# Graph aggregation on 8 cores: adj laid out in DRAM in blocks of 512 KB, with contiguous runs of 4 KB

## The edit

The host lays out the rows as 64 blocks of 128 x 1,024 floats (512 KB) and the columns, load by load, as blocks of 128 x 1,024 floats or, for the small last loads, of 128 x the length of the load. A load of 1 MB reads two such blocks, so that each contiguous run is 4 KB; the destination in the ring is the same. The columns of a tile are cut into 2,048, 2,048, 2,048 and 1,024 in place of four times 1,792, and those of the last tile into 2,048, 2,048, 1,024, 640, 512, 384, 288 and 224.

```diff
--- before.py
+++ after.py
@@ -45,10 +45,12 @@
 H_SCALE = 2.0 ** 10
 ONE_FP8 = 0x3C
 
-DEG_CHUNK = OTHERS // 4
-
-DEG_PARTS = [[DEG_CHUNK] * 4] * (TILES - 1) + [[DEG_CHUNK] + [1536, 1216, 896, 640, 480, 352, 256]]
+PIECE = 1024
+DEG_CHUNK = 2 * PIECE
+
+DEG_PARTS = [[DEG_CHUNK] * 3 + [PIECE]] * (TILES - 1) + [[DEG_CHUNK] * 2 + [PIECE, 640, 512, 384, 288, 224]]
 assert all(sum(parts) == OTHERS for parts in DEG_PARTS)
+assert all(length % PIECE == 0 or length < PIECE for parts in DEG_PARTS for length in parts)
 SUMS = 1 + max(len(parts) for parts in DEG_PARTS)
 
 X_SLOTS = 3
@@ -80,8 +82,8 @@
 def build_program():
     nc = bass.Bass("TRN2", target_bir_lowering=False)
     x = nc.dram_tensor("x", [BATCHES, P, BATCH * F], FP32, kind="ExternalInput").ap()
-    rows = nc.dram_tensor("rows", [ROW_CHUNKS, P, ROW_GROUPS * R], FP32, kind="ExternalInput").ap()
-    cols = nc.dram_tensor("cols", [TILES, P, OTHERS], FP32, kind="ExternalInput").ap()
+    rows = nc.dram_tensor("rows", [GROUPS, P, R], FP32, kind="ExternalInput").ap()
+    cols = nc.dram_tensor("cols", [TILES * P * OTHERS], FP32, kind="ExternalInput").ap()
     w = nc.dram_tensor("w", [P, FH * F], FP32, kind="ExternalInput").ap()
     b = nc.dram_tensor("b", [1, F], FP32, kind="ExternalInput").ap()
     out = nc.dram_tensor("out", [TILES, P, F], FP32, kind="ExternalOutput").ap()
@@ -160,6 +162,15 @@
         s_final = sem("tile_final")
         s_out = sem("out_stored")
 
+        def rows_at(chunk):
+            g = chunk * ROW_GROUPS
+            return rows[g:g + ROW_GROUPS].rearrange("g p r -> p g r")
+
+        def cols_at(t, first, length):
+            start = P * (t * OTHERS + first)
+            width = min(length, PIECE)
+            return cols[start:start + P * length].rearrange("(q p w) -> p q w", p=P, w=width)
+
         def x_at(batch):
             if batch < OWN_BATCHES:
                 return x_own[:, batch * BATCH:(batch + 1) * BATCH, :]
@@ -205,11 +216,12 @@
 
                     sp.wait_ge(s_adj_used, n - SLOTS + 1)
                 if load[0] == "row":
-                    sp.dma_start(adj_ring[:, n % SLOTS, 0:ROW_GROUPS * R], rows[load[1]]).then_inc(s_adj[n % SLOTS], 16)
+                    sp.dma_start(adj_ring[:, n % SLOTS, 0:ROW_GROUPS * R].rearrange("p (g r) -> p g r", r=R),
+                                 rows_at(load[1])).then_inc(s_adj[n % SLOTS], 16)
                 else:
                     _, t, _, first, length = load
-                    sp.dma_start(adj_ring[:, n % SLOTS, 0:length], cols[t, :, first:first + length])\
-                      .then_inc(s_adj[n % SLOTS], 16)
+                    sp.dma_start(adj_ring[:, n % SLOTS, 0:length].rearrange("p (q w) -> p q w", w=min(length, PIECE)),
+                                 cols_at(t, first, length)).then_inc(s_adj[n % SLOTS], 16)
                 n += 1
 
             stores = ((0, TILES - 2), (TILES - 2, TILES - 1), (TILES - 1, TILES))
@@ -482,9 +494,17 @@
             return np.concatenate([a[first:], a[:first]])
 
         x_c = rolled(x).reshape(BATCHES, BATCH, P, F).transpose(0, 2, 1, 3).reshape(BATCHES, P, BATCH * F)
-        rows_c = rolled(adj[first:end].T).reshape(ROW_CHUNKS, ROW_GROUPS, P, R).transpose(0, 2, 1, 3)\
-            .reshape(ROW_CHUNKS, P, ROW_GROUPS * R)
-        cols_c = rolled(adj[:, first:end])[R:].T.reshape(TILES, P, OTHERS)
+        rows_c = rolled(adj[first:end].T).reshape(GROUPS, P, R)
+        cols_t = rolled(adj[:, first:end])[R:].T.reshape(TILES, P, OTHERS)
+        blocks = []
+        for t, parts in enumerate(DEG_PARTS):
+            at = 0
+            for length in parts:
+                width = min(length, PIECE)
+                block = cols_t[t, :, at:at + length].reshape(P, length // width, width).transpose(1, 0, 2)
+                blocks.append(block.reshape(-1))
+                at += length
+        cols_c = np.concatenate(blocks)
         in_maps.append({"x": np.ascontiguousarray(x_c), "rows": np.ascontiguousarray(rows_c),
                         "cols": np.ascontiguousarray(cols_c), "w": w, "b": b})
     nc = build_program()
```

## The computation

```python
h = relu(layernorm(x))                  # x: 8192 x 256
A = (adj != 0)                          # adj: 8192 x 8192, float32
hidden = h @ W + b                      # W: 256 x 256
deg = sum(A, axis=0)                    # over the rows: one count per column of adj
out = x + (A @ hidden) / deg[:, None]
```

## Baseline

| What | Value |
| --- | --- |
| Time, median of 3 runs (lowest, highest) | 231.26 us (231.17, 231.89) |
| Profiled execution: span of the slowest core | 226.8 us |
| Spans of the 8 cores | 224.7 to 226.8 us |
| TensorE, VectorE, ScalarE, GpSimd busy | 68%, 73%, 29%, 16% |
| DMA queue of the loads, share of 16 engines | 95.5% |
| Read from HBM, mean rate over the span | 71.57 MB, 320 GB/s |
| In the chain that ended last: DMA, VectorE, ScalarE | 70%, 11%, 4% |

### Its profile

One profiled execution on the slowest core, in us unless ns is written; L12 is line 12 of the kernel. 1 busy time (PEld: TensorE's weight loads), 2 busy tenths in 40 slices (PEclk: granted clock), 3 DMA queues, 4 the chain that ended last, 5 costly groups with the idle time before them and its releaser, 6 DMA issues.

```text
span 226.8 us, 2498 instructions; the slowest of 8 cores (224.7 to 226.8 us)
## 1 busy us (share of the span) xinstructions
PE 155.1 (68%) x688; PEld 73.1 (32%) x688; DVE 166.4 (73%) x344; ACT 66.1 (29%) x119; POOL 37.2 (16%) x23
## 2 busy tenths in 40 slices
PE   0027999999999999999799699899959600000000
PEld 0002444444444443444344244344348500000000
DVE  0379888877876685587876569747587777799785
ACT  0274446353562551515325053250040000000000
POOL 1012530330303313043032122303000000000000
PEclk9999999999999999999999999999979975555555
DMA  5999999999999999999999999999999999999981
GB/s 127 285 329 349 320 318 370 315 337 331 334 340 335 327 333 337 338 305 350 358 319 329 351 326 343 338 325 330 338 332 343 331 339 341 346 338 336 331 296 62
DMA packets 13327, 72.77 MB, mean 321 GB/s; under 512 B 1409, under 2 KB 2818, under 8 KB 9218
## 3 DMA queue, kind: packets, MB, share of 16 engines
q1 hardware_dynamic: 13168, 72.36, 95.5%
q10 hardware_dynamic: 146, 0.26, 0.5%
HBM read 71.57 MB, written 1.05 MB: 320 GB/s over the span
## 4 chain that ended last, share of the span: by engine, by line
DMA 70%; issue 12%; DVE 11%; ACT 4%; SPq 1%; DVEq 1%; ACTq 0%
DMA adj_ring<-rows 42%; DMA adj_ring<-cols 28%; ACT h_full L249 4%; DVE flags L353 3%; DVE veps L316 2%; DVE newt L324 1%; DVE mask L339 1%; SPq L201 1%; DVE x_own L378 1%; DVE mv L313 1%; DVE stats L306 1%; DVE rstd L329 0%; DVE newt L327 0%; SPq L208 0%; DVE shift L332 0%
## 5 line engine op out<-in xcount | busy, mean ns | idle before, releaser
L353 DVE TENSOR_SCALAR_CACHE_REDUCE flags<-adj_ring 128x1792 uint8<-128x1792 f32 (+7 forms) x36 | 64.8, 1810 | 15.7 <-DMA adj_ring<-cols 15.0
L448 PE MATMUL ps_z<-mask,h_hi 128*128 128x512 fp8e5 x256 | 67.4, 387 | 1.2 <-POOL h_lo L230 1.2
L448 PE MATMUL ps_z<-mask,h_lo 128*128 128x512 fp8e5 x256 | 67.0, 385 | 0.0
L339 DVE TENSOR_SCALAR mask<-adj_ring 128x2048 uint8<-128x2048 f32 x32 | 46.3, 1447 | 23.9 <-DMA adj_ring<-rows 23.8
L230 POOL TENSOR_TENSOR h_lo<-h_full,h_hi 128x1024 f16<-128x1024 f32 x16 | 36.4, 2276 | 117.3 <-ACT h_hi L260 117.3
L437 PE MATMUL ps_count<-mask,ones 128*128 128x512 fp8e5 x128 | 33.7, 386 | 19.8 <-DVE mask L339 19.8
L249 ACT ACTIVATE h_full<-x_ring,shift,rstd 128x256 f32<-128x256 f32 x56 | 29.1, 590 | 24.1 <-DVE shift L332 24.1
L448 PEld LDWEIGHTS ps_z<-mask,h_hi 128*128 128x128 f16 x256 | 25.2, 99 | 33.2 <-issue 4.3
L448 PEld LDWEIGHTS ps_z<-mask,h_lo 128*128 128x128 f16 x256 | 25.4, 99 | 31.5 <-issue 2.2
L437 PEld LDWEIGHTS ps_count<-mask,ones 128*128 128x128 f16 x128 | 12.3, 98 | 35.9 <-issue 22.2
L306 DVE BATCH_NORM_STATS2 stats<-x_ring 128x6 f32<-128x256 f32 x56 | 19.6, 413 | 0.0
(11 more groups left out here) (25 smaller groups left out, 41.5 us busy)
## 6 DMA issues: line engine op xcount, KB each, us to landing
adj_ring<-rows SPq DMA_DIRECT2D x32, 1024.0 KB, 21.5
adj_ring<-cols SPq DMA_DIRECT2D x29, 896.0 KB, 17.3
x_ring<-x SPq DMA_DIRECT2D x14, 512.0 KB, 17.2
x_own<-x SPq DMA_DIRECT2D x2, 512.0 KB, 7.2
adj_ring<-cols SPq DMA_DIRECT2D x1, 768.0 KB, 16.4
out<-x_own SPq DMA_DIRECT2D x1, 768.0 KB, 6.5
adj_ring<-cols SPq DMA_DIRECT2D x1, 608.0 KB, 15.3
adj_ring<-cols SPq DMA_DIRECT2D x1, 448.0 KB, 13.4
```

Source lines behind the costliest of these rows:

```text
L339: nc.vector.tensor_scalar(mask[:, g:g + ROW_GROUPS, :].rearrange("p g r -> p (g r)"), adj_ring[:, n % SLOTS, 0:ROW_GROUPS * R], 0.0, float ...
L353: nc.vector.tensor_scalar(flags[:, i % 2, 0:length], adj_ring[:, n % SLOTS, 0:length], 0.0, None, ALU.not_equal, ALU.add, accum_out=deg_pa ...
L448: last = nc.tensor.matmul(ps_z[fh][ih][:, :], h_part[:, h_slot(g), fh * P:(fh + 1) * P], moving(g, ih), start=(g == 0 and h_part is h_hi), ...
```

## Timing with the edit

The kernel now needs 2.1% more time.

The changed kernel took 236.05 us (235.95 to 236.18), the kernel before 231.43 us (231.17 to 231.89). The ratio is 1.0206, with a 95% interval from 1.0183 to 1.0229: slower by 4.6 us.

The account below looks back on a forecast made before the run. The prediction took the DMA transfers to bound the kernel: 231.3 us, less 2.1 for a denser reading order, plus 0.2 at the tail, gave 229.4 us, between 224.5 and 235.5.

Parts of the forecast that it names:

- The transfers bound the kernel: From 30 to 215 us the DMA share is 1.00; only the read rate and the last few loads can move the end.
- Some 7,040 packets more: In the loads of adj: 4,096 more packets for the rows and some 2,944 for the columns, with the same bytes.
- The rate does not follow the packet: Row and column stages, at 335 and 337 GB/s, were read as nearly level, so memory shared by the cores is the limit.
- A denser reading order gains 1%: Over 215 us of full transfers, reading contiguous 512 KB blocks was put at 2.1 us gained, an estimate.
- 0.2 us lost at the end through the new cut: Tail behind the 640-column load: one more count and about 320 more columns, while that load lands 0.5 us earlier.
- The strongest way to the other side: Both stages: some 25 ns per packet, 7,040 over 16 engines adding 11 us, giving 242 us; slower had chance 0.33.
- The estimate of 222 us: Whole kernel at 351 GB/s per core, from the skill's 702 GB/s for two cores; no run showed it yet.

## Review

### Why the prediction was wrong

The main cause is a fixed cost of each packet on its DMA engine: 9 ns beside the bytes. The change made 7,040 packets more, and 7,040 x 9 ns over 16 engines is 4.0 us of the 4.6 us by which the kernel became slower. With 4 KB runs kept, but the two halves of a partition side by side in DRAM again, the kernel was still 2.3% slower than before; with the column loads cut as in the change, but runs of up to 8 KB, it was 0.3% slower. Those two kernels differ by the same 7,040 packets, and by 4.41 us (233.87 and 229.46 us on one chip).

- *The transfers bound the kernel.* Right. In the changed kernel the DMA engines were at least 97% busy in every stretch from 30 to 215 us, and the end moved with the last loads: in the two traces, which lie 7.8 us apart, the last column load landed at 221.3 us before and at 228.9 us after.
- *Some 7,040 packets more.* Right: 13,327 packets before, 20,367 after.
- *The rate does not follow the packet, since 335 and 337 GB/s in the row and column stages are nearly level, so the shared memory is the limit.* This is the step that failed. The two stages have mean packets of 6.88 and 7.28 KB (the column stage was not of 7 KB packets alone, as the prediction read it: 331 of its packets had 8 KB or more). At 9 ns a packet their rates must differ by 0.15%, or 0.5 GB/s, where stretches of one stage already differ by 10 GB/s (329 to 339). The comparison could not see the cost that it was to rule out. The packet durations of the trace before could: 159, 272 and 309 ns for 4,096, 7,168 and 8,192 bytes are most common, which is 0.0366 ns a byte and 9 ns besides. Packets also take longer than that: such stalls make 43.6 of the 212.4 us of each engine before. The shared memory may be behind them, which no run shows. They did not follow the packet size: with runs of 8, 4 and 2 KB on one chip they made 42.9, 43.1 and 43.2 us. The fixed part comes on top of them.
- *A denser reading order gains 1%, or 2.1 us.* Nothing of it was seen. With the same 4 KB packets, the kernel with a partition's halves side by side took 1.0231 (1.0191 to 1.0271) and the one with blocks 1.0206 (1.0183 to 1.0229) times the kernel before, and these intervals overlap.
- *0.2 us lost at the end through the new cut.* The right sign; the size is not settled. With the new cut and 8 KB runs, the kernel took 229.46 us against 228.81, a loss of about 0.6 us (ratio 1.0004 to 1.0050, so 0.1 to 1.1 us), and its column loads also lay in another order in DRAM.
- *The strongest way to the other side: 25 ns for each packet, 242 us.* The mechanism was the right one, its size nearly three times too large, since it came from the same two rates. It stood as the other side, not as the forecast.
- *The estimate of 222 us, at 351 GB/s for a core.* It did not come true. With 4 KB runs one core got 324 to 331 GB/s in the two stages. The Trainium skill, "DMA: Bandwidth & Descriptors", section "iDMA fabric", has about 702 GB/s for two cores that both stream 1 MiB loads with 4 KiB rows, which is 351 for each; for this kernel, with all eight cores at work, the measurement decides.

The Trainium skill, "DMA: Bandwidth & Descriptors", section "Why small descriptors are slow (HBM only)", names a fixed cost of about three cycles for each packet; with the 850 MHz that the same page gives for the fabric, that is an estimated 3.5 ns. The traces agree that there is a fixed cost and put it at 9 ns; what it consists of they do not show. By the page's figure 7,040 packets would be an estimated 1.6 us; by the traces they are 4.0 us, and the measurement decides.

### What to carry to other kernels

When the DMA engines are busy all the time, as here at 97% and more, what each packet costs them is time of the kernel (7,040 packets more, at 9 ns over 16 engines, are 4.0 us, and 4.41 us were measured). So read the packet durations by size: two sizes give the cost of a byte and the cost of a packet. Longer contiguous runs then win as long as they cut the number of packets (here 2 KB, 4 KB and 8 KB runs took 243.99, 233.87 and 229.46 us on one chip), and how the 4 KB runs are ordered in DRAM made no difference that these runs could tell (1.0231 and 1.0206 times the kernel before). Before two nearly equal rates are read as "no effect", work out how far apart the effect would put them.

### What was not expected of the hardware

The SyncE instruction that issues a load of rows became longer with the number of its packets. These lines are its durations (shortest, median, longest, in ns), first for the kernel before, then the changed kernel's loads of columns and of rows, then the kernel with 4 KB runs and a partition's halves side by side, and last the one with 2 KB runs:

```profile
L208 SPq DMA_DIRECT2D adj_ring<-rows x32: 327/534/1142, 2.0 to 130.4; - x32
```
```profile
L223 SPq DMA_DIRECT2D adj_ring<-cols x36: 328/368/5735, 5.0 to 224.5; - x36
L219 SPq DMA_DIRECT2D adj_ring<-rows x32: 367/1462/5226, 2.0 to 135.9; - x32
```
```profile
L223 SPq DMA_DIRECT2D adj_ring<-rows x32: 540/1117/5302, 2.0 to 133.3; - x32
```
```profile
L224 SPq DMA_DIRECT2D adj_ring<-rows x32: 368/2376/5010, 2.0 to 149.3; - x32
```

The median of a row load went from 534 ns to 1,462 (1,117 with the halves side by side) and, at 2 KB, to 2,376 ns, and single issues took over 5 us. With 2 KB runs SyncE's issues, those of columns and x included, fill 65% of the chain that ended last, against 1% in the kernel before. The DMA share of the stretches from 30 to 208 us stays at 0.96 and above in all of these kernels, on every core, so the queue was seldom empty for it. What makes the issue wait was not tried.

The trace has 16 landings for each load, one from each DMA engine, and these also drift apart. From the first to the last part of a column load it took 5.3 us before and 7.2 us after (mean of the 18 loads before the last eight, and of all cores). This may go with the order of the blocks more than with the packets: it was 5.9 us with 4 KB runs and a partition's halves side by side, 5.1 us with 8 KB runs and the new cut, and 7.5 us with 2 KB runs in blocks. In the last 12 us before the last column load landed, the DMA engines stood idle for 0.8 us before and for 1.8 us after (mean of all cores); the DMA share from 220 to 226 us is 0.55 in the changed kernel, whose last load was issued only at 224.5 us. The about 0.6 us of the 4.6 that the fixed cost does not explain is close to the loss measured with the new cut and 8 KB runs; how much of it the spread of the landings makes was not separated.
